# First maxima from three projections and half the keys; the other projections, the values and the modulation rows between the maxima tiles

### What does this kernel compute?

```python
mod = (_silu(L0_c) @ L0_wmod).reshape(L0_c.shape[0], 6, 1, -1)
sa, ca, ga, sb, cb, gb = (mod[:, 0], mod[:, 1], mod[:, 2], mod[:, 3], mod[:, 4], mod[:, 5])
ga = (2 * (ga >= 0) - 1) * jnp.maximum(jnp.abs(ga), 0.25)
gb = (2 * (gb >= 0) - 1) * jnp.maximum(jnp.abs(gb), 0.25)
h = _layernorm(x, axis=-1) * (1 + ca) + sa          # x: 1 x 2048 x 256
...
q = (h @ Wq + bq).reshape(Bn, Nn, H, d)             # H = 16, d = 16
k = (h @ Wk + bk).reshape(Bn, Nn, H, d)
v = (h @ Wv + bv).reshape(Bn, Nn, H, d)
att = _softmax(jnp.einsum('bnhd,bmhd->bnmh', q, k) / math.sqrt(d), axis=2)
x = x + ga * (jnp.einsum('bnmh,bmhd->bnhd', att, v).reshape(Bn, Nn, Dn) + h)
```

### What was edited?

Three projections (keys 0 and 1, queries 0) feed the first maxima: the tiles that need only the first half of the keys, eight of 16, come first. Two more projections of keys follow those three in TensorE's order and feed the other eight. Five projections that stood in front, the values and the three modulation rows become fillers, in 46 halves over the 42 steps. ScalarE copies the modulation rows out, and GpSimd instead of VectorE computes the gate and shift rows from them. GpSimd's residual tiles are divided otherwise around the splits of the maxima: 4 and 7 instead of 8 and 3. Loads of the inputs and the work of VectorE in the front are put in another order, and some scratch tiles lie in other memory.

```diff
-PROJECTIONS = [("k", 0), ("k", 1), ("q", 0), ("k", 2), ("k", 3), ("q", 1), ("q", 2), ("q", 3)]
-ITEMS = [(which, c, ft) for which, c in PROJECTIONS for ft in range(KT)]
-EASY = 10
-
-FILL = [("v", 0), ("v", 1), ("i", 10), ("i", 11)] + [("v", i) for i in range(2, 8)] + [("i", n) for n in range(12, 16)]
-AHEAD = 2
-BEFORE = 13
+ITEMS = [("k", 0, 0), ("k", 1, 0), ("q", 0, 0), ("k", 2, 0), ("k", 3, 0)]
+EASY = len(ITEMS)
+ITEMS += [("k", 0, 1), ("k", 1, 1), ("q", 0, 1), ("k", 2, 1), ("k", 3, 1)]
+ITEMS += [("q", c, ft) for c in range(1, NC) for ft in range(KT)]
+K_DONE = 10
+
+FILL = [("v", 0), ("i", 5), ("v", 1), ("i", 6), ("v", 2), ("i", 7), ("v", 3), ("i", 8), ("v", 4), ("i", 9),
+        ("v", 5), ("i", 10), ("v", 6), ("i", 11), ("v", 7), ("i", 12), ("i", 13), ("i", 14), ("i", 15),
+        ("row", 1), ("columns", 0), ("row", 2), ("row", 0)]
+FILL_PARTS = [(f, part) for f in range(len(FILL)) for part in range(2)]
+BEFORE = 17
+ROW_BANKS = {1: 6, 2: 4, 0: 5}
 MI = G * TPC
 QD = 32
 NQ = P // QD
 MAX_LOADS = NM * NQ
 ROW_UNIT = 2.0 ** 15
+FIRST_ORDER = [i for i in range(MI) if i % 2 == 0] + [i for i in range(MI) if i % 2]
+FILL_STEPS = 2 * (MI + LEAD)
...
+        def q_rows(g, c):
+            return [(HALF * b + DH * r, qd[Q_PART[r]].rearrange("(h b d) n -> b d h n", b=2, d=DH)[b][
+                     :, GP * g:GP * (g + 1), bass.ts(c, CH)]) for b in range(2) for r in range(BLK)]
+
+        def fill_parts(s):
+            n = len(FILL_PARTS)
+            return FILL_PARTS[n * s // FILL_STEPS:n * (s + 1) // FILL_STEPS]
...
-            for c in range(NC):
+            def load_x(c):
                 sp.dma_start(x[:, TPC * c:TPC * (c + 1), :], x_v[:, TPC * c:TPC * (c + 1), :]).then_inc(x_in_s[c], 16)
+
+            load_x(0)
             sp.dma_start(wk_sb[:], wk.rearrange("(k p) n -> p k n", p=P)).then_inc(wqk_in, 16)
             sp.dma_start(wq_sb[:], wq.rearrange("(k p) n -> p k n", p=P)).then_inc(wqk_in, 16)
+            for c in range(1, NC):
+                load_x(c)
...
-            def load_k(g, sem_):
+            def load_k(g, sem_, keys=slice(0, T)):
                 for b in range(2):
                     for r in range(BLK):
                         row = HALF * b + DH * r
-                        sp.dma_start(kst[row:row + DH, GP * g:GP * (g + 1), :],
-                                     kd[K_PART[r]].rearrange("(h b d) n -> b d h n", b=2, d=DH)[b][:, GP * g:GP * (g + 1), :]
+                        sp.dma_start(kst[row:row + DH, GP * g:GP * (g + 1), keys],
+                                     kd[K_PART[r]].rearrange("(h b d) n -> b d h n", b=2, d=DH)[b][:, GP * g:GP * (g + 1), keys]
                                      ).then_inc(sem_, 16)
...
-            store_items(0, EASY - 1)
-            stored(sp, items_of("q", (0,), 0))
-            load_q(0, 0)
-            stored(sp, items_of("k", range(NC), 0))
-            load_k(0, kst_in[0])
-            store_items(EASY - 1, EASY)
+            EARLY_KEYS = CH * (NC // 2)
+            store_items(0, 2)
+            stored(sp, (0, 1))
+            load_k(0, kst_in[0], slice(0, EARLY_KEYS))
+            store_items(3, EASY)
+            stored(sp, (3, 4))
+            load_k(0, kst_in[1], slice(EARLY_KEYS, T))
+            sp.wait_ge(kst_in[1], 16 * LOADS)
             load_k(1, kst_in[1])
             sp.wait_ge(q_in, 16 * LOADS)
             load_q(1, 0)
-            stored(sp, items_of("k", range(NC), 1))
-            stored(sp, items_of("q", (0,), 1))
+            store_items(EASY, K_DONE)
+            stored(sp, range(EASY, K_DONE))
             sp.wait_ge(q_in, 16 * LOADS * 2)
             load_k(2, kst_in[2])
             load_k(3, kst_in[2])
-            store_items(EASY, max(n for which, n in FILL[:BEFORE] if which == "i") + 1)
+            store_items(K_DONE, max(n for which, n in FILL[:BEFORE] if which == "i") + 1)
             sp.wait_ge(nm_s, 1)
             store_max(0)
+            for m in range(NM):
+                row = HALF + KR + m
+                sp.dma_start(qst[row:row + 1, 0, 0:GP, :].rearrange("p k (j n) -> p (k j) n", j=TPC)[:, :, 0:QD],
+                             nmp[MI // 2:MI, m, :]).then_inc(nm_in, 16)
...
+            def row_of_bank(j, k):
+                if k == 0:
+                    pe.wait_ge(cb_ready, 1)
+                    pe.wait_ge(mod_in, 32)
+                    if ROW_BANKS[j] == 6:
+                        pe.wait_ge(v_s, 7)
+                    else:
+                        pe.wait_ge(q32_s, len(ITEMS) - EASY + ROW_BANKS[j] - 5)
+                last = nc.tensor.matmul(ps[:, ROW_BANKS[j], :], cb[:, k, :], wmod_sb[:, k, CH * j:CH * (j + 1)],
+                                        start=k == 0, stop=k == KT - 1)
+                if k == 1:
+                    last.then_inc(mrow_ps, 1)
+
+            def last_columns(part):
+                if part == 0:
+                    pe.wait_ge(v_s, 8)
+                for j in range(6 + 2 * part, 8 + 2 * part):
+                    for k in range(KT):
+                        last = nc.tensor.matmul(ps[:, 7, j:j + 1], wmod_sb[:, k, P * j:P * (j + 1)],
+                                                c_sil[0][:, k:k + 1], start=k == 0, stop=k == KT - 1)
+                if part == 1:
+                    last.then_inc(mcol_ps, 1)
+
+            def fill(f, part):
+                which, n = FILL[f]
                 if which == "v":
-                    project_v(n, parts)
+                    project_v(n, (part,))
+                elif which == "i":
+                    project(n, (part,))
+                elif which == "row":
+                    row_of_bank(n, part)
                 else:
-                    project(n, parts)
-
-            pe.wait_ge(consts, 1)
-            transposes(0, 0)
+                    last_columns(part)
...
             pe.wait_ge(mod_a, 16)
             pe.wait_ge(c_ready, 1)
             mod_columns(0, wmod_sb, 7, range(4))
+            pe.wait_ge(consts, 1)
+            transposes(0, 0)
             transposes(0, 1)
             pe.wait_ge(ones_s, 1)
             pe.wait_ge(reach_s, 1)
@@ -616,25 +668,13 @@
             pe.wait_ge(scaled_s, 1)
             project(0)
             project(1)
+            pe.wait_ge(scaled_s, 2)
+            project(2)
             transposes(0, 2)
-            for n in range(2, 6):
-                project(n)
+            project(3)
             transposes(0, 3)
-            for n in range(6, EASY):
-                project(n)
-
-            pe.wait_ge(mod_in, 32)
-            pe.wait_ge(cb_ready, 1)
-            pe.wait_ge(hT_s, KT * NC)
-            for j in range(3):
-                last = mod_row(wmod_sb, cb, j, j)
-            last.then_inc(mrow_ps, 1)
-            pe.wait_ge(mcol_ready, 1)
-            mod_columns(0, wmod_sb, 7, range(6, 10))
+            project(4)
             pe.wait_ge(wv_in, 32)
...
-            def fill_beside(i, p):
-
-                f = AHEAD + i // 3 * 2 + i % 3
-                if i % 3 < 2 and f < len(FILL):
-                    fill(f, (p,))
-
-
             pe.wait_ge(kst_in[0], 16 * LOADS)
             pe.wait_ge(q_in, 16 * LOADS)
-            pe.wait_ge(mrow_read, 1)
-            for i in range(MI):
+            for s, i in enumerate(FIRST_ORDER):
+                if i == 1:
+                    pe.wait_ge(kst_in[1], 16 * LOADS)
                 for p in range(2):
-                    maxima(0, i, p, 2 * i + p)
-                    fill_beside(i, p)
+                    maxima(0, i, p, 2 * s + p)
+                    for f, part in fill_parts(2 * s + p):
+                        fill(f, part)
             pe.wait_ge(mx_read, 2 * MI)
-            pe.wait_ge(kst_in[1], 16 * LOADS)
+            pe.wait_ge(kst_in[1], 32 * LOADS)
             pe.wait_ge(q_in, 16 * LOADS * 2)
             for i in range(LEAD):
                 for p in range(2):
                     maxima(1, i, p, 2 * MI + 2 * i + p)
-                    fill_beside(MI + i, p)
+                    for f, part in fill_parts(2 * (MI + i) + p):
+                        fill(f, part)
             pe.wait_ge(vb_s, MT // 2)
             pe.wait_ge(vconst, 1)
             pe.wait_ge(kst_one, 16 * 2 * NM)
             pe.wait_ge(q32_s, len(ITEMS) - EASY)
             pe.wait_ge(kst_in[2], 32 * LOADS)
+            pe.wait_ge(mrow_read, 3)
+            pe.wait_ge(mcol_ready, 2)
             unit(0, 0, 2, first=True)
...
+                if ITEMS[n][0] == "q":
+                    act.wait_ge(scaled_s, 2)
                 item(n)
+                if ITEMS[n][0] == "q":
+                    act.wait_ge(lo_s, n + 1)
+                    act.dma_start(item_home(n), halves_of(n)).then_inc(slot_out[n % SLOTS], 16)
+                    stored(act, (n,))
+                    for row, src in q_rows(0, 0):
+                        act.dma_start(qst[row:row + DH, 0, 0:GP, :], src).then_inc(q_in, 16)
...
+                    act.wait_ge(mrow_ps, 1 + (1, 2, 0).index(n))
```

(227 more changed lines are left out.)

### What did one profiled run look like?

How to read it: one execution, slowest core, us unless ns; L and a number is a source line. 1 busy time by engine, 2 the same in 40 slices (tenths; PEclk the granted TensorE clock), 3 DMA queues, 4 the chain that set the end, 5 groups by cost and what they waited for, 6 DMA issues and landing times.

```text
span 1002.8 us, 22233 instructions
## 1 busy us (share of the span) xinstructions
PE 891.7 (89%) x7744; PEld 384.3 (38%) x7744; DVE 839.6 (84%) x1200; ACT 668.3 (67%) x1296; POOL 448.3 (45%) x603
## 2 busy tenths in 40 slices
PE   4988899999999999999999999998777889998866
PEld 3443122232232232232232322322225567776655
DVE  6589999999999999999999999994547654847783
ACT  0212599898898898898898988997733424553312
POOL 2043698420220284465444646267444830045562
PEclk9999799999999999999999999998897999998988
DMA  7291000015101101101101221120001225435221
GB/s 190 100 141 48 30 5 11 10 24 175 32 7 35 30 7 34 32 7 34 32 6 33 62 64 61 30 47 5 7 6 44 101 87 160 126 122 149 80 69 58
DMA packets 93039, 57.72 MB, mean 58 GB/s; under 512 B 51382, under 2 KB 88086, under 8 KB 92950
## 3 DMA queue, kind: packets, MB, share of 16 engines
q1 hardware_dynamic: 80886, 43.46, 16.9%
q0 software_dynamic: 7552, 11.35, 3.7%
q10 hardware_dynamic: 4512, 1.67, 0.8%
HBM read 28.64 MB, written 22.54 MB: 51 GB/s over the span
## 4 chain that ended last, share of the span: by engine, by line
PE 44%; ACT 14%; issue 13%; DVE 13%; POOL 9%; DMA 4%; SPq 2%; ACTq 1%; DVEq 0%; POOLq 0%
PE ps L703 13%; ACT prob L1162 13%; PE ps L646 8%; PE ps L672 6%; PE ps L900 3%; DVE mxp L1438 3%; PE ps L581 2%; PE ps L926 2%; PE ps L592 1%; DMA d_raw<-down_w 1%; DVE x L1742 1%; DVE xh L1324 1%; SPq L394 1%; POOL d_raw L2096 1%; POOL d_lo L2212 1%
## 5 line engine op out<-in xcount | busy, mean ns | idle before, releaser
L1162 ACT ACTIVATE prob<-ps 128x512 f32<-128x512 f32 x1024 | 553.1, 595 | 76.8 <-PE ps L672 41.6
L1438 DVE TENSOR_REDUCE mxp<-ps 128x2 f32<-128x1024 f32 x512 | 595.9, 1215 | 8.5 <-PE ps L646 7.3
L703 PE MATMUL ps<-prob,vp 128*32 128x256 f32 x4096 | 331.6, 396 | 24.9 <-ACT prob L1162 11.7
L646 PE MATMUL ps<-kst,qst 48*128 48x512 f16 x1024 | 201.5, 391 | 10.7 <-DVE mxp L1438 10.2
L672 PE MATMUL ps<-qst,kst 50*128 50x512 f16 x1024 | 200.2, 384 | 7.7 <-DMA qst<-nmp 4.0
L703 PEld LDWEIGHTS ps<-prob,vp 128*32 128x32 f32 x4096 | 81.5, 108 | 190.4 <-ACT prob L1162 103.5
L646 PEld LDWEIGHTS ps<-kst,qst 48*128 48x128 f16 x1024 | 49.1, 93 | 224.9 <-issue 160.5
L672 PEld LDWEIGHTS ps<-qst,kst 50*128 50x128 f16 x1024 | 89.0, 94 | 53.0 <-ACT prob L1162 20.5
L2051 POOL TENSOR_TENSOR att_u<-o_x,rec 128x256 f32<-128x256 f32 x16 | 10.1, 633 | 133.1 <-DVE rec L1462 132.9
L2028 POOL DMA_DIRECT2D qst<-nmp x120 | 62.3, 527 | 4.5 <-POOL nmp L2005 4.4
L2002 POOL TENSOR_SCALAR nms<-nmT 128x32 f32<-128x32 f32 x16 | 4.8, 298 | 122.9 <-DVE nmT L1449 117.6
(11 more groups left out here) (307 smaller groups left out, 1149.2 us busy)
## 6 DMA issues: line engine op xcount, KB each, us to landing
xg<-x_slots SPq DMA_DIRECT2D x46, 128.0 KB, 2.2
y_slots<-ysb SPq DMA_DIRECT2D x46, 128.0 KB, 2.0
x_slots<-zero SPq DMA_DIRECT2D x10, 512.0 KB, 3.0
att_t<-att_u SPq DMA_DIRECT2D x248, 8.0 KB, 1.8
qst<-q_parts SPq DMA_DIRECT2D x96, 32.0 KB, 1.9
kst<-k_parts SPq DMA_DIRECT2D x24, 128.0 KB, 5.5
gu_raw<-gu_stage POOLq DMA_DIRECT2D x4, 704.0 KB, 4.2
x<-x SPq DMA_DIRECT2D x4, 512.0 KB, 9.3
```

The source lines that it names most:

```text
L646: last = nc.tensor.matmul(ps[:, 2 * p + b, :], qst[rows, g, a, P * j:P * (j + 1)], kst[rows, GP * g + a, CH * m:CH * (m + 1)], start=True, ...
L703: last = nc.tensor.matmul(ps[VW * k:VW * (k + 1), 7, own], vp[:, g, t, k, :], prob[:, t % 2, k, own], start=t == 0 and half == 0, stop=t = ...
L1162: nc.scalar.activation(prob[:, t % 2, k, :], ps[:, banks[(G * t + k) % len(banks)], :], ACT.Exp, scale=exp_scale).then_inc(p_s, 1)
L1438: nc.vector.tensor_reduce(own, ps[:, 2 * p:2 * p + 2, :], AX.X, ALU.max).then_inc(mx_read, 1)
```

### How long did it take before?

| | |
|---|---|
| time, median of 3 | 1004.51 us (1003.32 to 1004.99) |
| the profiled execution: its time, its span | 1004.97 us, 1002.8 us |
| busy: PE, DVE, ACT, POOL | 891.7, 839.6, 668.3, 448.3 us |
| reductions of maxima on VectorE | 512, mean 1215 ns |
| exponentials on ScalarE | 1024, mean 595 ns |

### What happened to the run time?

Change in run time: +0.44%.

| | before | after |
|---|---|---|
| time, median of 20 | 1006.12 us (1001.70 to 1009.73) | 1011.28 us (1001.87 to 1015.12) |
| ratio to before | | 1.0044, 95% interval 1.0026 to 1.0062 |
| the profiled execution: its time, its span | 1004.97, 1002.8 us | 1005.03, 1003.3 us |

The change made the kernel slower by 0.44%. Its trace shows the loss and what hid it there. The front first, as in the earlier trace rows: the first projection and the first maxima (timeline: start, us, engine, line, operation, count, idle before).

A forecast was written before the change was run, and what follows sets the result against it. VectorE's reductions were taken to set the pace from 58 us to the end of the attention units. First scores 4.5 us sooner and a stall of 8.5 us sum to +4, or 1008.5 us, range 1000.5 to 1012.

The forecast's parts named there:

- A front of about 17 us less: Front before attention: first projection near 20 us instead of 22.65, first maxima near 41, some 17 us earlier.
- Fillers set the stage: First maxima to first scores: 42 steps of 1.38 us plus four extra halves, 62 us instead of 51; 4.5 us gained.
- GpSimd late by 11 us, TensorE by 8.5: Split for unit 2: eleven residual tiles and head copies make it some 11 us late; TensorE, then VectorE stand about 8.5 us.
- The sum: Whole kernel: 4.5 us gained at first scores, 8.5 us lost at unit 2, +4 us, or 1008.5 us.
- The way to the other side: Maxima stage: fillers pack better than 1.38 us, front ends near 37, 3.5 us remain: 1001 us; chance of faster 0.27.

### Why was the prediction right?

The main cause: attention runs in units (512 queries by 4 heads), and GpSimd splits the maxima of each unit into the parts that are loaded for its scores. Between these splits it adds token tiles to the residual. Such a residual tile takes it 3.76 us, and the change puts eleven of them between the splits for units 1 and 2 instead of seven. The split for unit 2 began at 182.9 us, 11 us after VectorE had the maxima ready, and TensorE waited 7.9 us for the loads behind it. Behind that wait VectorE stood still for 8.0 us (timelines of TensorE and VectorE, after):

```profile
190.35 0.61 PE L686 MATMUL ps<-kst,qst 48*128 48x512 f16 x2 [7.91 <-DMA qst<-nmp]
```

```profile
191.00 1.23 DVE L1473 TENSOR_REDUCE mxp<-ps 128x2 f32<-128x1024 f32 x1 [8.03 <-PE ps L686]
```

The reductions keep VectorE busy through the units that follow, and nothing made up for it: the lag behind the kernel before was 4.2 us at the output of unit 2 (233.59 against 229.37) and still 4.2 us at that of unit 13 (657.87 against 653.66). The division of the tiles alone, put into the kernel before, gave 1.0086 of its time with the same wait (8.0 us); the change with seven tiles left between the splits, and the other five behind the second, had no such wait and took 999.88 us, 0.9935 of before.

- **A front of about 17 us less.** Forecast: first projection near 20, first maxima near 41. The trace shows 19.2 and 40.4.
- **Fillers set the stage.** Forecast: with a filler (a projection or a modulation row) beside every maxima tile, every step takes 1.38 us, the stage 62 us, and the first scores come near 104.5, 4.5 us sooner. Most steps took 1.38 us; the stage took 64.7 us, as TensorE waited 0.7 us near its start and 1.1 us for the last copy, and some steps near 98 us were slower (granted clock 0.62 from 97.5 to 102 us). The first scores came at 105.3, 4.1 us sooner than before, whose first score starts at 109.4 (the 109.03 of the forecast is a maxima operation ahead of it):

```profile
109.41 0.66 PE L672 MATMUL ps<-qst,kst 50*128 50x512 f16 x2
```

  The output of unit 0 came 5.3 us sooner, so the term was 0.8 us too small. Two things differ behind the first scores, and no run separates them: in before ScalarE loaded its table for the exponentials only at 108.7 (1.28 us), while after the change it was loaded at 41.3; and in before TensorE was at its lower level there. In the windows of before and after around the first scores (us, then busy time and count of PE, PEld, DVE, ACT and POOL, granted clock, DMA share, GB/s) the granted clock is 0.50 and 0.79:

```profile
105.00:110.00 5.00, 2.82 (x12) 0.47 (x10) 5.00 (x6) 2.55 (x3) 1.24 (x2) 0.50 0.01 1
```

```profile
105.00:110.00 5.00, 4.49 (x28) 1.18 (x32) 3.97 (x4) 3.11 (x7) 4.58 (x6) 0.79 0.00 0
```

- **GpSimd late by 11 us, TensorE by 8.5.** This was forecast. The split began 11.4 us after the start of VectorE's last step for these maxima (182.89 against 171.46), in before 0.4 us after it (177.12 against 176.75), so it was 11 us late. The wait was 7.9 us, as the loads in before were some 3 us early and not 1 to 2 us as forecast. That is an estimate: after the change TensorE went on 7.5 us behind the split (190.35), which in before would be 184.6, and there unit 2 began at 187.7. Yet the whole cost was larger than forecast: from 5.3 us ahead to 4.2 us behind, 9.5 us. After the wait TensorE was at the lower of its two levels, 1.2 GHz (granted clock 0.50 from 190 to 195 us, window of after), and from the output of unit 1 to that of unit 2 it lost another 0.6 us.

```profile
190.00:195.00 5.00, 4.65 (x28) 0.80 (x28) 3.01 (x3) 2.17 (x4) 2.50 (x4) 0.50 0.16 39
```

- **The sum.** Forecast: -4.5 and +8.5 make +4, or 1008.5 us. Found at the outputs: -5.3 and +9.5. That the two errors of about one microsecond cancel is luck, and +4 became +4.2. The medians differ by 5.2 us, with the stretch behind attention in them.
- **What the forecast left out.** The gate rows on GpSimd (104.7 to 117.7, 13.0 us) are not in its sum. They cost nothing only because they end, with four residual tiles behind them, 0.4 us before the maxima for unit 1 are there (132.74 against 133.10); that was luck too. And it took the stretch behind attention as fixed, which it is not: there GpSimd's multiply of the last token rows and VectorE's ranking of the experts meet or miss each other, for several microseconds. In the profiled executions, where they met in the kernel before and missed each other after the change, that hid nearly all of the loss (spans 1002.8 and 1003.3 us). With the multiply held until the ranking was done, before and after took 1001.46 and 1005.48 us, which is the forecast difference.

The way to the other side, fillers that pack better than 1.38 us a step so that first scores come 12 us sooner, did not happen: TensorE was busy without a gap from 50 to 90 us and the steps there kept their 1.38 us.

### What carries over to other kernels?

When work that sets the pace is started sooner, look at every engine that must feed it next: GpSimd had 2.6 us of idle time ahead of its deadline and the loads behind it were some 3 us early, so it had less than 6 us to give, though it was busy for 45% of the span only. Background work should stand behind the hand-over that others wait for; here eleven tiles instead of seven ahead of it made TensorE wait 8 us, and with four of them moved behind it there was no wait. And one profiled execution can hide a loss of some microseconds, so compare moments inside the traces, stage by stage, with the spread of the times beside them.

### What was not expected of the hardware?

VectorE's small operations between operands in on-chip memory stood still while GpSimd ran a multiply of 128 x 1024: a mark of 128 x 32 took 2.43 us instead of 0.18, comparisons of 128 x 256 took 3.30 and 2.56 us instead of 0.42. Each of the three ended 0.05 to 0.3 us after the multiply beside it. As these operations lie on the path of TensorE, that cost up to 5 us: TensorE waited 2.2 us for the mark when they missed each other, 4.5 us when the mark met the multiply, and 7.3 us when two comparisons did.

The Trainium skill, "SBUF — State Buffer", section "Who interferes with whom", says that VectorE and GpSimd share a pair of ports, that a VectorE operation with two inputs in that memory, or a `tensor_scalar` in a mode that uses both ports, holds off or is held off by GpSimd, and that "the other **fully blocks** (not throttle)". The trace agrees: the comparisons have two inputs and the mark is a `tensor_scalar` (in which mode it ran, no trace shows), and each ended only when GpSimd's multiply had ended. The section also says that whoever issues first holds the ports; by the starts of the records the measurement differs, as the mark's record starts 0.03 us and the first comparison's 0.65 us ahead of the multiply's, and VectorE still was the one that waited. Whether a record starts at the moment of issue, no run here shows.
